# Two transformer layers on one core: order of the first loads and projections, and who sends the parts at two phase borders

## What was changed

In the first phase three of the four transfers of X are issued by ScalarE after the Silu of the conditions instead of before it; the column of the decay leaves the conditions and is waited for with the identity; the first three tiles of the first projection come ahead of the second turn; all of K is set to -1 by DVE at the phase's start instead of in eight pieces by GpSimd. The stores of the third and fourth batch's parts are issued by ScalarE at the start of attention; before, SyncE issued the third at the end of the projections and the fourth in attention. At the end of attention DVE takes the indices of the last routed part ahead of a normalisation, and the plan behind it. GpSimd waits there for the earlier sends only, and the next phase waits for the last ones, its first weights issued ahead of that wait. The first results are sent after the last rows.

```diff
@@ phase_linear_attention
-        conditions = [(cT[:, 0, :], ins["L0_cT"]), (cT[:, 1, :], ins["L1_cT"]),
-                      (m_col[:], bass.AP(ins["L0_attn_m"].tensor, 0, [[1, H], [0, DH], [1, 1]]))]
+        conditions = [(cT[:, 0, :], ins["L0_cT"]), (cT[:, 1, :], ins["L1_cT"])]
+        decay = bass.AP(ins["L0_attn_m"].tensor, 0, [[1, H], [0, DH], [1, 1]])
...
                 sp.dma_start(wmod[0][:], ins["L0_wmod"]).then_inc(s_wmod, 16)
+                sp.dma_start(m_col[:], decay).then_inc(s_consts, 16)
                 sp.dma_start(k.ident[:], consts[:, 0:P]).then_inc(s_consts, 16)
...
-                for b in range(B):
-                    act.dma_start(k.X[:, b * TB:(b + 1) * TB, :].rearrange("p t d -> p (t d)"), xv[b]).then_inc(s_late[b - 1] if b else s_load, 16)
+                def tokens(b):
+                    return act.dma_start(k.X[:, b * TB:(b + 1) * TB, :].rearrange("p t d -> p (t d)"), xv[b])
+
+                tokens(0).then_inc(s_load, 16)
                 act.wait_ge(s_spare, 1)
                 k.load_table(ACT.Silu)
                 act.wait_ge(s_c, 16 * len(conditions))
                 nc.scalar.activation(cs[:], cT[:], ACT.Silu).then_inc(s_silu, 1)
+                for b in range(1, B):
+                    tokens(b).then_inc(s_late[b - 1], 16)
+                act.wait_ge(s_consts, 32)
                 nc.scalar.activation(m_sig[:, 0:1], m_col[:], ACT.Sigmoid).then_inc(s_sig, 1)
...
-                pe.wait_ge(s_consts, 16)
+                pe.wait_ge(s_consts, 32)
                 turn(0)
                 pe.wait_ge(s_w, 16 * len(loads))
                 for i in range(G + 4):
-                    if i + 1 < G:
+                    if 0 < i < G - 1:
                         turn(i + 1)
...
                     if i < G:
                         project(i, range(GT - 1))
+                    if i == 0:
+                        turn(1)
...
                 for g in range(G):
-                    wait_pos(pool, s_x, g)
-                    chain.link(nc.gpsimd.memset(K[64 * (g // QUADS) + 32:64 * (g // QUADS) + 64, g % QUADS, :, :], -1.0))
                     pool.wait_ge(s_gated, g + 1)
...
                 nc.vector.memset(k.ones[:], 1.0)
+                nc.vector.memset(K[:], -1.0)
                 statistics(0)
@@ phase_qkv
-                for b in range(B - 1):
+                for b in range(B - 2):
                     sp.wait_ge(s_split, 2 * (b + 1) * BG)
                     store_batch(sp, part, dram, s_store, b)
@@ phase_attention (parcel and half_index now live beyond the phase)
+        first.index = half_index
...
                 fill_slot(sp, bufs, dram, s_slot[1], 0, 1)
-                store_batch(sp, part, dram, s_store, B - 1)
                 max_rows(0)
...
                 weigh(B - 1)
+                pool.wait_ge(s_sent, POOL_SENDS[B - 1])
                 send(B - 1, 0, 2 * GT)
-                pool.wait_ge(s_sent, POOL_SENDS[B])
...
+                for b in (B - 2, B - 1):
+                    store_batch(act, part, dram, s_store, b)
                 k.load_table(ACT.Exp)
                 rows_out(0, p_max)
...
+                    if u == LAST + 7:
+                        locate(B - 1)
                     if u:
                         normalise(u - 1)
+                    if u == LAST + 7:
+                        dve_have(k, chain_r, z, first.rank[0:1, GT, :], True)
+                        dve_plan(k, chain_r, z, 0, EARLY)
                     if u == LAST + 6:
                         choose(B - 1)
-                    if u == LAST + 7:
-                        locate(B - 1)
-                        dve_have(k, chain_r, z, first.rank[0:1, GT, :], True)
-                        dve_plan(k, chain_r, z, 0, EARLY)
@@ phase_experts1
+                weights(0)
+                sp.wait_ge(s_rest, POOL_SENDS[B])
                 for n in range(EARLY):
                     token_rows(n)
-                    weights(n)
+                    if n + 1 < EARLY:
+                        weights(n + 1)
...
                 pool_features(k, pool, chain, r, b)
-                results_of(0)
                 pool.wait_ge(s_chosen, count(DVE_CHOICES, B, "pick"))
                 pool_weights(k, pool, chain, r, tile0)
                 pool.wait_ge(s_chosen, count(DVE_CHOICES, B, "index"))
+                pool.wait_ge(s_rest, POOL_SENDS[B])
                 for i in range(2 * GT):
                     pool_send(k, r, rows, i, s_rest)
-                for n in range(1, NB):
+                for n in range(NB):
                     results_of(n)
```

More of the change, by code:

```diff
@@ L520, in _ @@
                     if i == 2:
-                        dve.wait_ge(s_consts, 16)
+                        dve.wait_ge(s_consts, 32)
                         dve.wait_ge(s_prep, PREP)
@@ L1347, in pe_ranks, with phase_attention @@
     return nc.tensor.matmul(dst[:, 0:(n + 1) * E], k.all_one[:], earlier, start=False, stop=True, skip_group_check=True)
-def phase_attention(k, V, C, part, dram, bufs, s_store, s_begin, s_slot, packed, rows, s_pads, before, route_w, signals, taken, plan):
+def phase_attention(k, V, C, part, dram, bufs, s_store, s_begin, s_slot, packed, rows, s_pads, before, route_w, signals, taken, plan, parcel, half_index):
     nc = k.nc
@@ L1373, in phase_attention @@
         mrows = tmp("mrows", [12, 2, GN], BF16)
-        parcel = tmp("parcel", [P, 6 * F1])
         raw = parcel[:, 0:2 * F1].rearrange("p (i f) -> p i f", i=2)
@@ L2158, in build @@
         signals = k.sems("route", "piece taken chosen scaled sent")
+        parcel, half_index = k.sb("parcel", [P, 6 * F1]), k.sb("half_index_kept", [P, 2, GT], U32)
         route_w = (k.w_out, k.w_route, k.b_gated)
@@ L2189, in build @@
             phase_attention(k, V, C, part, (q_dram, k_dram), bufs, s_store, s_begin, s_slot, packed, rows, s_pads, before, route_w,
-                            signals, taken, plan)
+                            signals, taken, plan, parcel, half_index)
         phase_experts1(k, C, rows, packed, results, plan, taken, before, route_w, signals)
```

## The computation

```python
mod = (silu(L0_c) @ L0_wmod)                    # six vectors per batch: shifts, scales, gates
h = layernorm(x) * (1 + ca) + sa                # x: 4 batches x 1024 tokens x 128
x = x + ga * linear_attention(h)                # normalised q and k, no softmax, decay n ** sigmoid(m)
x = x + gb * experts0(layernorm(x) * ...)       # 8 experts, best 2
mod = (silu(L1_c) @ L1_wmod)
x = x + ga * softmax_attention(layernorm(x) * ...)   # 16 heads of 8, 1024 keys
x = x + gb * experts1(layernorm(x) * ...)       # 8 experts, best 2, hidden size 512
```

## The kernel as it stood

| what | before |
|---|---|
| median of 3 runs | 1348.54 us (1341.75 to 1349.55) |
| PE busy | 1111.6 us (83%) |
| DVE busy | 1057.2 us (79%) |
| ACT busy | 890.5 us (66%) |
| POOL busy | 471.9 us (35%) |
| granted TensorE clock, mean | 0.921 |
| DMA share of the slices from 21 to 109 us | 0.9 to 1.0 |
| first sixteen reductions of row maxima in attention | 386.21 to 404.40 us |
| PE waiting for the barrier before attention | 11.7 us, once |
| PE waiting for the barrier after attention | 9.3 us, once |
| longest wait of PE for token rows in the last phase | 9.9 us, once |

### One profiled run, no edit

How to read it: one execution, slowest core, us unless ns; L and a number is a source line. 1 busy time by engine, 2 the same in 40 slices (tenths; PEclk the granted TensorE clock), 3 DMA queues, 4 the chain that set the end, 5 groups by cost and what they waited for, 6 DMA issues and landing times. The chain is left out here.

```text
span 1342.4 us, 23506 instructions
## 1 busy us (share of the span) xinstructions
PE 1111.6 (83%) x8588; PEld 551.3 (41%) x8588; DVE 1057.2 (79%) x1699; ACT 890.5 (66%) x1624; POOL 471.9 (35%) x634
## 2 busy tenths in 40 slices
PE   4765499997747999999989999989999895969990
PEld 3542277776412333332323333323333232758870
DVE  4786767766678999998899988999898962767663
ACT  4432344443615898887878887878878784858870
POOL 1024155555700312312206104033022173376662
PEclk9887799999767999998989998989999997989995
DMA  6993000000380232321002000111000012568745
GB/s 246 408 409 125 0 1 0 0 0 1 109 322 28 85 105 67 115 104 25 3 25 82 33 3 24 49 41 49 26 2 2 1 66 99 221 247 277 266 170 188
DMA packets 51100, 135.12 MB, mean 101 GB/s; under 512 B 9946, under 2 KB 16242, under 8 KB 46896
## 3 DMA queue, kind: packets, MB, share of 16 engines
q1 hardware_dynamic: 34912, 81.11, 17.4%
q10 hardware_dynamic: 10064, 39.85, 7.5%
q0 software_dynamic: 6016, 12.74, 2.7%
HBM read 62.87 MB, written 72.25 MB: 101 GB/s over the span
## 5 line engine op out<-in xcount | busy, mean ns | idle before, releaser
L1763 DVE TENSOR_REDUCE halfmax<-p_m 128x2 f32<-128x1024 f32 x512 | 600.7, 1219 | 50.7 <-PE p_m L1595 44.9
L1748 ACT ACTIVATE prob<-p_s 128x512 f32<-128x512 f32 x1024 | 551.7, 595 | 112.4 <-PE p_s L1611 91.8
L1622 PE MATMUL p_out<-prob,Vs 128*32 128x256 f32 x4096 | 334.3, 399 | 23.9 <-ACT xn L1711 16.1
L1595 PE MATMUL p_m<-K,Q 48*128 48x512 bf16 x1024 | 209.4, 406 | 47.7 <-DVE halfmax L1763 30.8
L1611 PE MATMUL p_s<-Q,K 51*128 51x512 bf16 x1024 | 213.3, 388 | 1.2 <-DMA Q<-mrows 0.8
L1622 PEld LDWEIGHTS p_out<-prob,Vs 128*32 128x32 f32 x4096 | 82.1, 109 | 202.0 <-issue 119.6
L1595 PEld LDWEIGHTS p_m<-K,Q 48*128 48x128 bf16 x1024 | 49.7, 93 | 251.0 <-issue 143.9
L900 POOL TENSOR_TENSOR mid_parts<-hT,mid_parts 128x512 fp32r<-128x512 f32 x64 | 83.7, 1308 | 91.8 <-ACT mid_parts L825 91.8
L2062 POOL DMA_INDIRECT results<-scaled,index x92 | 96.2, 1046 | 53.0 <-DVE scaled L2102 29.3
L1611 PEld LDWEIGHTS p_s<-Q,K 51*128 51x128 bf16 x1024 | 84.4, 95 | 42.3 <-ACT prob L1748 21.1
L1471 POOL TENSOR_TENSOR mparts<-top,ones 128x16 bf16<-128x16 f32 x32 | 7.7, 241 | 252.5 <-DVE top L1769 230.2
(11 more groups left out here) (420 smaller groups left out, 1806.8 us busy)
## 6 DMA issues: line engine op xcount, KB each, us to landing
slot_rows<-fill ACTq DMA_DIRECT2D x1, 33800.0 KB, 88.3
w_ring<-packed_weights SPq DMA_DIRECT2D x23, 1026.5 KB, 5.2
got<-slot_rows SPq DMA_DIRECT2D x23, 520.0 KB, 5.9
packed_weights<-parcel SPq DMA_DIRECT2D x8, 1024.0 KB, 5.0
Q<-q_parts SPq DMA_DIRECT2D x64, 96.0 KB
K<-k_parts SPq DMA_DIRECT2D x64, 96.0 KB
parcel<-in_L_ffn_W SPq DMA_DIRECT2D x16, 256.0 KB, 5.3
q_parts<-part SPq DMA_DIRECT2D x4, 768.0 KB, 4.7
```

The source lines that it names most:

```text
L1595: last = nc.tensor.matmul(pair_of(("top", u, n))[:, par * GN:(par + 1) * GN], Q[rows_of, q, pair, at:at + P], K[rows_of, q, pair, kh * GN: ...
L1622: last = nc.tensor.matmul(p_out[32 * h:32 * h + 32, part * HQ:(part + 1) * HQ], Vs[:, quad(u) % 2, kt, h, :], prob[:, kt % 2, h, part * HQ ...
L1748: nc.scalar.activation(prob[:, kt % 2, h, :], score_tile(4 * kt + h)[:, :], ACT.Exp).then_inc(s_exp, 1)
L1763: nc.vector.tensor_reduce(halfmax[:, u % 2, n, :], pair_of(("top", u, n))[:, :].rearrange("p (a s) -> p a s", a=2), AX_X, ALU.max).then_in ...
```

## On the chip

Run time went down by 1.2%.

The changed kernel took 1328.47 us (median of 4 runs, 1326.61 to 1332.64), the kernel before, run beside it, 1348.03 us (1341.75 to 1349.55). The ratio on record is 0.9882, 95% [0.9861, 0.9902]: 1.2% faster, about 15.9 us of 1345. It is not the quotient of these two medians, which stand 19.6 us apart: the kernel before scatters by 8 us over its four runs, and in the larger sets beside the experiments its medians were 1345.24 us (29 runs) and 1344.50 us (19 runs). The profiled executions, 1344.21 and 1328.47 us, differ by 15.7 us.

What follows compares the result with a forecast made beforehand. Something other than arithmetic was taken to set the pace at three places: the start and both borders of attention. Terms 2.7, 5.8 and 5.5 us sum to 14.0: 1348.5 - 14.0 = 1334.5; predicted 1334 us, range 1327 to 1343.

Steps and rivals of the forecast that it cites:

- Setting K by DVE falls into a wait: Start of the first phase: DVE's fill of K falls into a wait; no term of its own.
- The earlier start: First phase: Silu near 4.6, first projection 4 us earlier, second group's 2.5 to 3 us; term 2.7 us.
- The border before attention: Barrier before attention: near 379.7 instead of 385.12 with stores sent by ScalarE, whose issues take 15 us; term 5.8 us.
- The border after attention: End of attention: sends end near 1121 to 1122, first block turns near 1132 instead of 1137.56; term 5.5 us.
- The later, long wait for token rows stays: Phase after attention: the wait for the last block's rows hangs on DVE's plan and stays.
- The other side: Start of attention: ScalarE's stores contend with loads, take 34 us instead of 15, exponentials 9 us late; about 1349 us.

Runs made afterwards that it cites:

- the tail's order alone: Kernel before with only the tail's part: last routed part's indices earlier, last sends' wait in next phase, first weights ahead, first results after last rows; 1343.29 against 1344.50 us.

## Afterwards

### Why the prediction was right in its total and wrong in its parts

The forecast was 1334 us in 1327 to 1343, from a gain of 14.0 us; 1328.47 us and a gain of about 15.9 us were measured. That the total came so near is luck: the first phase brought more than was forecast, the two phase borders less, and the errors nearly cancel. Of the 5.5 us between 1334 and 1328.47, some 3 to 4 belong to the starting point, since 1348.5 us was the median of three runs and larger sets of the kernel before have 1345.24 and 1344.50. Each part was put into the kernel before by itself and measured:

| part | forecast | alone on the chip |
|---|---|---|
| first phase: X behind the conditions, projection ahead of the turn | 2.7 us | 5.1 us [3.1, 7.1] |
| first phase: K set by DVE, off GpSimd's loop | 0 | 4.4 us [2.3, 6.6] |
| stores by ScalarE, border before attention | 5.8 us | 3.5 us [1.6, 5.4] |
| tail's order, border after attention | 5.5 us | 2.2 us [0, 4.4] |

**The main cause of the measured gain is the first phase: its two halves, run alone, gave 9.5 of 15.2 us, the two borders 5.7.** The forecast had it the other way round, 2.7 and 11.3. In the trace of the whole change the first phase ends 8.4 us earlier and the borders bring 7.9 us net, so the shares are not sharp; what is sharp is the loop over the token groups in the first phase, in which four groups take 34.0 us instead of 39.3, because GpSimd's memsets of K no longer run in it.

- *Setting K by DVE falls into a wait, so moving it off GpSimd was priced at nothing.* This step failed: the 4.4 us that the move is worth alone were missing. GpSimd's memset of K, 1.80 us, ran beside a small instruction of DVE in two of the loop's steps, and that instruction took 1.81 us instead of 0.22 and ended 0.08 us after the memset. The two holds are 2 x 1.59 = 3.2 us; the other 2 us of the 5.3 go with the clock, as TensorE was granted 0.87 of it in that stretch and 1.00 without the memsets. Over eleven traces both always come together: two holds and 0.87 to 0.92 of the clock with the memsets in the loop, no hold and 1.00 without; that the holds bring the low clock is likely, but no run separates the two. With the memsets moved to an earlier place on GpSimd itself the stretch took 34.0 us too, and the kernel 6.2 us less [3.6, 8.9], so the place was the cause and not the engine that fills K. The Trainium skill, SBUF — State Buffer, section "Who interferes with whom", states that DVE shares one pair of SBUF ports with GpSimd, that a `tensor_scalar` can enter a mode that uses this pair too and then contends for it, and that whoever issues first holds the pair for its whole instruction while the other is blocked. By that rule the held instruction should end just behind the memset; the trace agrees, 73.37 and 73.29 us. Both rows were in the trace of before; the prediction priced K's fill on the engine it goes to, and never asked what it had cost on the engine it leaves. As for the fill itself, with the rest of the start left as it was it did fall into a wait: the first projection started at 20.77 us, 20.75 before. With the earlier start it does not: it takes 6.88 us, ScalarE waits 1.43 us for the statistics behind it, and the first projection starts at 16.86 us instead of 14.78.
- *The earlier start, by three transfers of X issued behind the first Silu and a projection ahead of the second turn.* Right about the order of events: Silu at 4.95 us (forecast 4.6), the first projection 3.9 us earlier (4), the second group's 2.75 (2.5 to 3). These are the figures with K's fill on DVE in front. Without it they are 6.0 and 4.7 us, and the part alone was worth 5.1 us. The 2.7 us was the right reading for both parts' start together, and too little for this part.
- *The border before attention, where all engines waited for SyncE to issue stores.* The wait was read rightly: DVE's idle time fell from 6.38 to 0.35 us, 6.0 against 5.8 forecast; ScalarE's twelve issues took 16.4 us against 15 and were over 4.6 us before its first work. What failed is the tacit step that attention, once begun, takes as long as before. With the stores moved alone it took 738.4 us instead of 735.2. The granted clock rose to 2.4 GHz 38.0 us after the first reduction of row maxima instead of 35.3, which goes with 1.2 us lost by the first evacuation (ScalarE's copy of an output out of PSUM), and between the first and the last evacuation 41.0 us were spent at 1.2 GHz instead of 37.5, which goes with the other 2. Of 6.0 us gained at the border about 3 are so given back. With SyncE issuing the same stores later the clock rose at 37.8 us, so the late rise isn't due to ScalarE's issuing.
- *The border after attention, where the barrier waited for the last token rows to land.* The mechanism was right: the sends end 0.8 us before the last evacuation instead of 4.0 behind it, the phase follows by 4.2 us instead of 10.6, and the first block waits inside it for the sends to land. The size was off: counted from the last evacuation, the first block's turn comes 3.7 us and the first expert product 4.8 us sooner, against 5.5. From the end of the last send to the first block's turn 13.3 us passed; the forecast had allowed 10 to 11, and the kernel before took 12.2. And the kernel with this part alone also has the longer attention, 738.8 us, so that 2.2 us is left. In the whole change both borders share one loss in attention: 6.0 + 4.8 - 2.9 = 7.9 us by the traces.
- *The later, long wait for token rows stays*: it did, 8.6 us against 9.9. It belongs to the eighth of 23 blocks, though, and not to the last one.
- *The other side*, stores that hold up ScalarE for 34 us, didn't come: 16.4 us.

Two things stay open. Why there is more time at the low clock later in attention, when only its start or its end was altered; and why the tail's order alone, which doesn't touch the start of attention, makes the low stretch there last 47.8 us instead of 44.4. Its barrier before attention was 0.6 to 0.9 us longer than the kernel before had it, in both traces.

### What to carry to other kernels

When work is moved from GpSimd to another engine, look in the old trace at what ran beside it: a short DVE instruction with one instance many times its median, ending with GpSimd's, is a cost that can go away with the move. DVE's busy sum counts it as work. Price a wait that a border loses only after asking what follows it: here a loop of 735 us gave back about half of the 6 us, so one part run alone tells more than the wait's length. Measure a part by several runs or by a steady inner stretch: the end of an unaltered phase scattered over 4.8 us between traces, the loop within it by 0.8. And look at the parts even when the total fits: here two wrong sizes made a right sum.

### What the runs showed of the hardware that was not expected

A memset by GpSimd, which only writes, held `tensor_scalar` instructions of DVE on other tiles until it ended: 1.81 us for one of 128 elements per partition that takes 0.22 alone, and 1.52 for one of 8 elements that takes 0.17. The BATCH_NORM and TENSOR_TENSOR instructions beside the same memsets were at most 0.15 us longer than elsewhere.

The same last three token groups of the first phase took 18.3, 16.2 and 20.8 us, longer the lower the clock that TensorE was granted there. Stretches from the fifth gating to the phase's end (columns: us, then busy us and instructions of PE, PEld, DVE, ACT, POOL; granted clock; DMA share; GB/s), kernel before:

```profile
100.80:119.06 18.26, 8.81 (x32) 5.56 (x32) 10.60 (x42) 3.12 (x6) 10.50 (x8) 0.78 0.35 139
```

the changed kernel:

```profile
94.46:110.68 16.22, 6.88 (x32) 3.79 (x32) 10.53 (x43) 3.48 (x7) 5.10 (x5) 0.99 0.84 335
```

and the kernel before with K alone set by DVE:

```profile
95.29:116.06 20.77, 11.94 (x32) 6.65 (x32) 10.53 (x43) 3.48 (x7) 5.10 (x5) 0.54 0.58 231
```

All three hold 32 matmuls. At 0.54 of the clock they keep TensorE busy for 11.94 us, at 0.99 for 6.88, and the stretch is 4.6 us longer. So a kernel that had just saved 5.3 us in the loop lost 2.5 of it in that trace behind the loop, and the changed kernel won 2.0 more. The clock of a whole execution goes with its time in the same way: of ten executions with K alone set by DVE, three had a mean granted clock of 0.925 and took 1338.3 to 1340.7 us, six had 0.915 to 0.917 and took 1342.0 to 1344.5. The trace shown, of 1343.75 us, is one of the six, so the 4.4 us of this part is a mean over both outcomes.

In the eleven traces of attention, 3.4 us more at 1.2 GHz between the first and the last evacuation went with 1.5 to 2.9 us more time, and 6.8 us more with 3.8 to 4.1.
